# Neighbourhood attention: key and query buffers that live through both images, a first quad loaded inside the convolution, three products, and weighted sums in three parts

## The chip, the cores and the metric

The kernel runs on one core of a Trainium2 chip. Its time is the device time of one execution in microseconds (us). TensorE is called PE below, VectorE DVE, ScalarE ACT, GpSimd POOL and SyncE SP. SP and POOL also issue the transfers that the text speaks of; a "q" behind an engine's name means its instruction sequencer.

## What is computed

Two images of 128 channels and 48 x 48 pixels go through a neighbourhood-attention layer, an out-convolution, a second attention layer over tokens and a mixture of experts. The change touches the first layer alone, which is in the reference:

```python
h = group_norm(x, gn_w, gn_b)
qkv = conv3x3(h, qkv_w, qkv_b)
q, k, v = ...                       # 8 heads of 16 channels
q = cosine_scale(q, scale); k = cosine_scale(k, scale)
kw = k[:, ih][:, :, :, iw]          # 7 x 7 neighbours of each pixel, clipped at the border
logits = jnp.einsum('bxynd,bxiyjnd->bxynij', q, kw)
a = softmax(logits over the 49 neighbours)
o = jnp.einsum('bxynij,bxiyjnd->bxynd', a, vw)
y = conv3x3(o, out_w, out_b) + skip
```

## The kernel before

`build_program` runs the stages one after the other. For each of the two images it calls `conv_stage` and then `near_stage`; `out_conv_stage` and the second layer follow. Each stage is a block in which every engine has its own instruction list, and at a block's end all engines meet at a barrier before the next block begins.

An image is cut into 6 bands of 8 rows (384 pixels). `conv_stage` convolves v, q and k band by band: 27 matmuls for each (9 taps, three products of high and low parts). ACT squares q and k, PE sums the squares of a head, ACT takes the root, DVE the reciprocal and the scaled value (`normed`), ACT rounds it to a high part (`hi`, L382) and DVE computes the rest (`lo`, L414). SP stores the four results of a band to `qk_store` in DRAM (L334). PE, ACT and DVE each write band 0 out and loop over bands 1 to 5 with `Fori`. At its end SP waits until all stores have landed.

`near_stage` handles 8 heads as 2 quads of 4. Its matmuls read `k_aug` and `q_aug` (tiles `n_k` and `n_q`), with 104 partitions: four slices of 16 rows per head (key parts high, low, high, low; query parts high, high, low, low, so that one matmul sums four products), and 40 mask rows (row and column classes) that make far pairs very negative. SP loads the key slices and POOL the query slices, 12 transfers each per quad (3 chunks of two bands by 4 slices; L510), the second quad's once the scores that read the old chunk are done. The masks come in at the stage's start into `probs` (L515, L516), and ACT (L613) and DVE (L651) round them into the buffers.

The work goes in steps: one step is one band of keys of one quad, 12 steps an image. In a step PE computes the scores of the 4 heads (`scores`, L541, into the two banks of `n_sc` in turn), ACT takes the exponentials into `n_p` (L636, or L639 and L640 for the narrow first and last band), and one step later PE multiplies them with v (`weighted`, L553, into `n_ob`: the rest of the band above, the part that the band above's keys give to this one, and the band's own part). When a band's sum is complete, ACT copies it to `n_ohi` (`split`, L621), DVE computes `n_olo` (L658), PE gathers numerator and denominator from both (`gather`, L579, into `n_nd`), and DVE takes the reciprocal (L661) and the product (L663). PE's order in a step is: scores of head 0, then of head 1, all of `weighted` for the step before, scores of heads 2 and 3, gather. PE issues in order, so that the next step's scores stand behind the gather.

Of the kernel before, what the change touches and what calls it, by code (L numbers as in the profile page):

```python
# [38 lines left out]
AUG = 4 * D0 + ROWCLS + COLCLS  # L39
# [76 lines left out]
def build_program(nc, x, prm, consts, kmask, qmask, onehot, qkv_w, out_w, w_head, w_v, w_o, rel_bias,  # L116
                  w_gate, w1, w3, w2, b3, qk_store, lut, bias_store, max_store, v_store, out):
    nc.disable_value_cache = True
    with ExitStack() as whole:
# [16 lines left out]
        with ExitStack() as layer0:  # L136
            o = sb("o", [P, IMGS, TOK], F32, layer0)
            with ExitStack() as qkv_ctx:
                cw_hi = sb("cw_hi", [P, TAPS, 3 * P], F32R, qkv_ctx)
                cw_lo = sb("cw_lo", [P, TAPS, 3 * P], F32R, qkv_ctx)  # L140
                v_keys = sb("v_keys", [P, TILES, H0, 2 * D0], F32, qkv_ctx)
                conv = ConvSems(sem)
                near = NearSems(sem)
                for img in range(IMGS):
                    conv_stage(env, conv, img, qkv_w, cw_hi, cw_lo, qk_store, v_keys)
                    near_stage(env, near, img, kmask, qmask, qk_store, v_keys, o)
            out_conv_stage(env, out_w, o)
# [124 lines left out]
class ConvSems:  # L272
    def __init__(self, sem):
# [14 lines left out]
        self.stored = [sem(f"c_stored{c}") for c in range(NCH)]  # L288


def conv_stage(env, S, img, qkv_w, w_hi, w_lo, qk_store, v_keys):
# [6 lines left out]
    with ExitStack() as ctx:  # L298
        qk = {n: sb(f"c_{n}{img}", [P, TOK], F32R, ctx) for n in ("q_hi", "q_lo", "k_hi", "k_lo")}
        w_f = sb(f"cw_f{img}", [P, TAPS, 3 * P], F32, ctx) if img == 0 else None  # L300
        h_f = sb(f"ch_f{img}", [P, TOK], F32, ctx)
# [4 lines left out]
               for b in "qk" for n in ("biased", "square", "root", "recip", "normed")}  # L306
# [20 lines left out]
        def _(sp):  # L327
            for g in range(3 if img == 0 else 0):
                sp.dma_start(w_f[:, g * GT:(g + 1) * GT, :], qkv_w[:, g * GT:(g + 1) * GT, :]).then_inc(S.w_in[g], 16)
            for n in range(BANDS):  # L330
                for i, b in enumerate("kq"):
                    sp.wait_ge(S.lo[b], done + n + 1)
                    for j, part in enumerate(("hi", "lo")):
                        sp.dma_start(qk_store[i, j, :, band_cols(n)], qk[f"{b}_{part}"][:, band_cols(n)].bitcast(F32))\  # L334
                          .then_inc(S.stored[n * BAND // CHUNK], 16)
            for c in range(NCH):
                sp.wait_ge(S.stored[c], 16 * 8 * (img + 1))

        @block.gpsimd
        def _(pool):  # L340
            pool.memset(h_hi[:, :, :].bitcast(F32), 0.0).then_inc(S.zeroed, 1)
            pool.memset(h_lo[:, :, :].bitcast(F32), 0.0).then_inc(S.zeroed, 1)
            pool.memset(v_keys[:, :, :, D0:2 * D0], 1.0).then_inc(S.zeroed, 1)

        @block.scalar
        def _(act):
            for b in range(BANDS):
                act.activation(h_f[:, band_cols(b)], t[:, img, band_cols(b)], ACT.Identity,
# [8 lines left out]
                act.activation(rows(h_hi, b), by_rows(h_f[:, band_cols(b)]), ACT.Copy).then_inc(S.h_hi, 1)  # L357
            def one_band(n):
# [5 lines left out]
                for b in "qk":  # L364
# [7 lines left out]
                    act.wait_ge(S.ssq[b], done + n)  # L372
# [7 lines left out]
                for b in "qk":  # L380
                    act.wait_ge(S.normed[b], done + n + 1)
                    act.activation(qk[b + "_hi"][:, bass.ds(n * BAND, BAND)], tmp["normed" + b][:, :],  # L382
                                   ACT.Copy).then_inc(S.hi[b], 1)

            one_band(0)
            with act.Fori(1, BANDS) as n:
                one_band(n)

        @block.vector
        def _(dve):  # L390
            for b in range(BANDS):
# [6 lines left out]
                dve.tensor_tensor(rows(h_lo, b), by_rows(h_f[:, band_cols(b)]), rows(h_hi, b).bitcast(F32),  # L398
                                  ALU.subtract).then_inc(S.h_lo, 1 if b < BANDS - 1 else 2)
            dve.wait_ge(S.zeroed, 3 * img + 3)  # L400
            def one_band(n):
# [10 lines left out]
                for b in "qk":  # L412
                    dve.wait_ge(S.hi[b], done + n + 1)
                    dve.tensor_tensor(qk[b + "_lo"][:, bass.ds(n * BAND, BAND)], tmp["normed" + b][:, :],  # L414
                                      qk[b + "_hi"][:, bass.ds(n * BAND, BAND)].bitcast(F32),
                                      ALU.subtract).then_inc(S.lo[b], 1)

            one_band(0)
            with dve.Fori(1, BANDS) as n:
                one_band(n)  # L420
# [45 lines left out]
class NearSems:  # L466
    def __init__(self, sem):
        self.mask_in = [sem("n_kmask_in"), sem("n_qmask_in")]
        self.masked = [sem("n_kmasked"), sem("n_qmasked")]
# [6 lines left out]
def near_stage(env, S, img, kmask, qmask, qk_store, v_keys, o):  # L476
# [5 lines left out]
    with ExitStack() as ctx:  # L482
        k_aug = sb(f"n_k{img}", [AUG, QUAD, TOK], F32R, ctx)
        q_aug = sb(f"n_q{img}", [AUG, QUAD, TOK], F32R, ctx)
# [8 lines left out]
        mask_rows = slice(4 * D0, AUG)  # L493

        mask_f = probs[:, :, :].rearrange("p a b -> p (a b)")
        aug = (k_aug, q_aug)

        def stage(eng, which):

            parts = (0, 1, 0, 1) if which == 0 else (0, 0, 1, 1)  # L500
            for quad in range(QUADS):
                for ch in range(NCH):
                    if quad:

                        last = min(2 * ch + 2, BANDS - 1)
                        eng.wait_ge(S.scores, ((q0 + quad - 1) * BANDS + last) * QUAD + QUAD)
                    tokens = slice(ch * CHUNK, (ch + 1) * CHUNK)
                    for r, part in enumerate(parts):
                        heads = qk_store[which, part, quad * QUAD * D0:(quad + 1) * QUAD * D0, tokens]
                        eng.dma_start(aug[which][r * D0:(r + 1) * D0, :, tokens].bitcast(F32),  # L510
                                      heads.rearrange("(s d) n -> d s n", d=D0)).then_inc(S.staged[which][ch], 16)

        @block.sync
        def _(sp):
            sp.dma_start(mask_f[mask_rows, 0:TOK], kmask).then_inc(S.mask_in[0], 16)  # L515
            sp.dma_start(mask_f[mask_rows, TOK:2 * TOK], qmask).then_inc(S.mask_in[1], 16)  # L516
            stage(sp, 0)

        @block.gpsimd
        def _(pool):  # L520
            stage(pool, 1)
# [8 lines left out]
        def _(pe):  # L530
            def scores(gq, kb, s):
                unit = (gq * BANDS + kb) * QUAD + s
                if gq == q0 and kb == 0:
                    pe.wait_ge(S.masked[0], QUAD * img + s + 1)
                    pe.wait_ge(S.masked[1], QUAD * img + s + 1)
# [9 lines left out]
            def add_weighted(quad, kb, qb, start, stop):  # L545
# [3 lines left out]
                for j, (col, end) in enumerate(QCOL):  # L549
# [9 lines left out]
            def weighted(gq, kb):  # L559
                quad, n = gq - q0, gq * BANDS + kb  # L560
                pe.wait_ge(S.exp, n * QUAD + QUAD + 1)
                if kb:
                    add_weighted(quad, kb, kb - 1, False, True).then_inc(S.out, 1)
                if n >= 2:
                    pe.wait_ge(S.o_lo, n - 1)
                if kb:
                    add_weighted(quad, kb - 1, kb, True, False)
                mm = add_weighted(quad, kb, kb, kb == 0, kb == BANDS - 1)
                if kb == BANDS - 1:
                    mm.then_inc(S.out, 1)  # L570
# [13 lines left out]
            for g in range(STEPS):  # L584
                gq, kb = band_at(g)
                if kb == 0 or kb % 2 == 1 and kb + 1 < BANDS:
                    ch = (kb + 1) // 2
                    for which in range(2):
                        pe.wait_ge(S.staged[which][ch], 16 * 4 * (gq + 1))
                for s in range(QUAD):  # L590
# [12 lines left out]
            weighted(*band_at(STEPS - 1))  # L603
# [4 lines left out]
        def _(act):  # L608
            if img == 0:
                act.sem_inc(S.exp, 1)  # L610
            act.wait_ge(S.mask_in[0], 16 * (img + 1))
            for s in range(QUAD):
                act.activation(k_aug[mask_rows, s, :], mask_f[mask_rows, 0:TOK], ACT.Copy).then_inc(S.masked[0], 1)  # L613
            act.wait_ge(S.masked[0], QUAD * (img + 1))
            act.wait_ge(S.masked[1], QUAD * (img + 1))

# [6 lines left out]
            for g in range(STEPS):  # L623
# [5 lines left out]
                for s in range(QUAD):  # L629
# [12 lines left out]
                    if s >= 2 and due:  # L642
# [5 lines left out]
        def _(dve):  # L648
            dve.wait_ge(S.mask_in[1], 16 * (img + 1))
            for s in range(QUAD):  # L650
# [1325 lines left out]
```

## Time and profile before

| | us |
|---|---|
| median of 3 runs | 3182.85 (3176.22 to 3191.7) |
| the profiled execution's own time | 3195.6 |
| its span, first to last instruction | 3193.8 |
| PE busy | 2758.7 (86%) |
| DVE busy | 2019.5 (63%) |
| ACT busy | 1464.2 (46%) |
| POOL busy | 278.2 (9%) |

The profiled execution is the one that the rows below come from. The stages follow each other: the convolution of image 0 ends on PE at 137.6 us of the span and its neighbourhood attention runs to 290; image 1 has 290 to 404 and 404 to 556; all that comes behind takes from 556 to 3194. Each engine's busy time is an average over these stages, so that a stage is read by its own rows.

### The profile page before, as it was taken

How to read it: one execution, taken by the hardware profiler on the slowest of the kernel's cores; microseconds unless marked ns; L12 is line 12 of the kernel's file. 1: busy time of each engine (PE TensorE's matmuls, PEld its weight loads, DVE VectorE, ACT ScalarE, POOL GpSimd, SP SyncE). 2: the span in 40 equal slices, each digit the busy share in tenths (PEclk: the TensorE clock that was granted, in tenths of full speed). 3: DMA queues.
4: the chain of work that ended last, by engine and by line, in shares of the span. 5: the costliest groups of instructions: out<-in, count | busy, mean ns of one | idle time of the engine just before them, and what ended most of it. 6: DMA issues, size and time to landing. Idle time of an engine off the chain costs nothing. (4 is left out here: it accounts for less than half of the span.)

```text
span 3193.8 us, 52156 instructions
## 1 busy us (share of the span) xinstructions
PE 2758.7 (86%) x16268; PEld 1866.3 (58%) x16268; DVE 2019.5 (63%) x3853; ACT 1464.2 (46%) x2357; POOL 278.2 (9%) x332
## 2 busy tenths in 40 slices
PE   6657936867999999999999999999999987999999
PEld 5646925743555555555555555455455466888888
DVE  4423424146766676676776777676677647777777
ACT  2244234142444444444444454444444445555555
POOL 0000010030000000000000000000000002111111
PEclk9867966976999999999999999999999977999999
DMA  2280163060000000000000000000000000000000
GB/s 78 58 108 3 50 98 42 11 208 19 3 11 13 12 5 11 12 5 11 13 3 11 13 3 11 14 11 5 11 11 1 1 1 3 3 5 5 5 5 6
DMA packets 112856, 71.75 MB, mean 22 GB/s; under 512 B 80129, under 2 KB 106561, under 8 KB 111849
## 3 DMA queue, kind: packets, MB, share of 16 engines
q1 hardware_dynamic: 110056, 59.14, 8.3%
q0 software_dynamic: 2304, 9.44, 2.3%
q8 instruction: 122, 2.00, 0.4%
q14 instruction: 86, 0.70, 0.2%
q10 hardware_dynamic: 288, 0.48, 0.0%
HBM read 47.67 MB, written 21.36 MB: 22 GB/s over the span
## 5 line engine op out<-in xcount | busy, mean ns | idle before, releaser
L1445 ACT ACTIVATE a_p<-a_s,a_bias_s 128x768 f32<-128x768 f32 (+1 forms) x912 | 743.3, 864 | 719.9 <-PE a_s L1329 478.4
L1514 DVE TENSOR_REDUCE a_tm<-a_m 128x6 f32<-128x768 f32 x864 | 826.5, 957 | 234.7 <-PE a_m L1313 221.1
L1339 PE MATMUL a_o<-a_p,a_v 128*64 128x384 f32 x3456 | 668.3, 503 | 0.3 <-ACT a_p L1445 0.3
L1313 PE MATMUL a_m<-a_k_hl,a_q_hh 64*128 64x384 f32 x1728 | 349.7, 401 | 126.4 <-DVE a_tm L1514 108.9
L1324 PE MATMUL a_s<-a_q_hh,a_k_hl 128*128 128x384 f32 x1728 | 414.7, 357 | 8.5 <-issue 7.3
L1313 PEld LDWEIGHTS a_m<-a_k_hl,a_q_hh 64*128 64x128 f32 x1728 | 164.8, 187 | 405.6 <-DVE a_tm L1514 393.2
L1339 PEld LDWEIGHTS a_o<-a_p,a_v 128*64 128x64 f32 x3456 | 206.3, 136 | 253.7 <-issue 242.3
L1324 PEld LDWEIGHTS a_s<-a_q_hh,a_k_hl 128*128 128x128 f32 x1728 | 290.9, 190 | 73.3 <-issue 59.2
L1329 PE MATMUL a_s<-a_q_lm,a_k_hl 64*128 64x384 f32 x1728 | 281.9, 395 | 0.0
L1294 POOL TENSOR_TENSOR tok<-tok,a_ho 128x384 f32<-128x384 f32 x96 | 96.3, 1003 | 1789.4 <-DVE a_ho L1551 1789.4
L1824 DVE SCALAR_TENSOR_TENSOR e_wf<-e_g_ps,e_b,e_wf 128x384 f32<-128x384 f32 x288 | 177.9, 618 | 112.1 <-ACT e_wf L1784 85.9
L1784 ACT ACTIVATE e_wf<-e_h_ps 128x384 f32<-128x384 f32 x288 | 141.6, 492 | 224.3 <-PE e_h_ps L1746 224.3
L1510 DVE TENSOR_TENSOR a_m<-a_m,a_bias_m 128x128 f32<-128x128 f32 (+2 forms) x640 | 130.0, 244 | 140.7 <-PE a_m L1313 136.0
L1830 DVE TENSOR_TENSOR e_alo<-e_wf,e_ahi 128x384 fp32r<-128x384 f32 x288 | 213.3, 741 | 0.0
L1329 PEld LDWEIGHTS a_s<-a_q_lm,a_k_hl 64*128 64x128 f32 x1728 | 133.4, 186 | 121.1 <-issue 121.1
L1483 DVE SCALAR_TENSOR_TENSOR a_s<-a_bias_s,a_s 128x155 f32<-128x155 f32 (+2 forms) x448 | 136.8, 359 | 61.2 <-PE a_s L1329 60.7
L541 PE MATMUL n_sc<-n_q,n_k 104*128 104x280 f32 (+3 forms) x352 | 74.4, 367 | 99.9 <-DMA n_k<-qk_store 91.7
L1791 ACT ACTIVATE e_ahi<-e_wf 128x384 fp32r<-128x384 f32 x288 | 148.8, 517 | 0.4 <-DVE e_wf L1824 0.4
L1869 POOL TENSOR_TENSOR t<-t,e_wf 128x384 f32 (+1 forms) x96 | 97.6, 1017 | 449.5 <-DVE e_wf L1838 449.5
L541 PEld LDWEIGHTS n_sc<-n_q,n_k 104*128 104x128 f32 x352 | 65.4, 259 | 112.0 <-DMA n_k<-qk_store 93.4
L1759 PE MATMUL e_z_ps<-e_ahi,e_whi 128*128 128x384 f32 x288 | 107.3, 372 | 25.3 <-DVE e_alo L1830 25.3
L1428 ACT ACTIVATE a_k_hl<-a_x,cst 128x384 fp32r<-128x384 f32 x96 | 55.8, 581 | 145.7 <-PE a_x L1306 145.7
(232 smaller groups left out, 4102.5 us busy)
## 6 DMA issues: line engine op xcount, KB each, us to landing
n_q<-qk_store POOLq DMA_DIRECT2D x48, 192.0 KB, 14.8
n_k<-qk_store SPq DMA_DIRECT2D x48, 192.0 KB, 15.6
v_store<-v_sb SPq DMA_DIRECT2D x6, 1152.0 KB, 5.2
a_v<-v_store SPq DMA_DIRECT2D x16, 432.0 KB, 4.1
e_wf<-w SPq DMA_DIRECT2D x3, 1536.0 KB, 9.8
a_q_lm<-max_store SPq DMA_DIRECT2D x192, 1.5 KB
t<-x SPq DMA_DIRECT2D x2, 1152.0 KB, 8.0
qk_store<-c_k_hi SPq DMA_DIRECT2D x12, 192.0 KB, 1.9
```

The lines of the kernel that those rows point to most:

```text
L541: mm = pe.matmul(sc[:, s % 2, bank, at:at + n * (end - col)], k_aug[:, s, tile * TILE:(tile + 1) * TILE], q[:, row:row + n, col:end], star ...
L1313: mm = pe.matmul(m_ps[:, k, 0:BAND], q_hh[b][rows(k), tile(qt)], every_other(k_hl[b], k, group), start=True, stop=True)
L1324: pe.matmul(s_ps[:, 2 * (g % 2) + k, 0:BAND], k_hl[a][:, tile(2 * j + k)], q_hh[a][:, chunk(c)], start=True, stop=False)
L1329: mm = pe.matmul(s_ps[:, 2 * (g % 2) + k, 0:BAND], k_hl[a][rows(k), tile(2 * j + k)], q_lm[a][rows(k), chunk(c)], start=False, stop=True)
L1339: mm = pe.matmul(o_ps[k * HALF:(k + 1) * HALF, 0, 0:BAND], vh[a][:, 2 * j + k, :], probs[:, 2 * ring(a, g) + k, :], start=(j == 0), stop=( ...
L1445: ins = act.activation(probs[:, 2 * ring(a, g) + first:2 * ring(a, g) + last, :], s_ps[:, 2 * (g % 2) + first:2 * (g % 2) + last, 0:BAND], ...
L1483: dve.scalar_tensor_tensor(sc, bias_s[a][:, u0:u0 + near[1] - near[0]], bias_s[a][:, side:side + 1], sc, ALU.subtract, ALU.add).then_inc(s ...
L1514: dve.tensor_reduce(to, m_ps[:, :, 0:BAND].rearrange("p b (t x) -> p b t x", x=TILE), AX.X, ALU.max).then_inc(s["max_read"], 1)
L1784: act.activation(silu[:, i % 2, :], h_ps[:, i % 2, 0:BAND], ACT.Silu).then_inc(s["silu"], 1)
L1791: act.activation(a_hi[:, i % A_RING, :], a_f[:, i % A_RING, :], ACT.Copy).then_inc(s["hi"], 1)
L1824: dve.scalar_tensor_tensor(a_f[:, i % A_RING, :], g_ps[:, i % 2, 0:BAND], b3_sb[:, i:i + 1], silu[:, i % 2, :], ALU.add, ALU.mult).then_in ...
L1830: dve.tensor_tensor(a_lo[:, i % A_RING, :], a_f[:, i % A_RING, :], a_hi[:, i % A_RING, :].bitcast(F32), ALU.subtract).then_inc(s["lo"], 1)
```

## The change

- `k_aug` and `q_aug` are allocated once for both images. They have three slices instead of four (key high, low, high; query high, high, low): the product of the two low parts is no longer added, which is a change of the arithmetic in the last bits. They have 88 partitions.
- The mask rows are filled once: POOL copies both masks in DRAM to a new `mask_store` and from there with 8 transfers into the buffers, during the first convolution. ACT's and DVE's mask copies are gone.
- The first quad of each image is loaded inside `conv_stage`: after each odd band SP (keys) and POOL (queries) wait until the stores of two bands have landed and issue that chunk's 3 transfers each. `near_stage` loads only the second quad, as before but with 3 slices.
- To make room, the high and low parts and the normalised input hold two bands in turn instead of the image, the root is written over the square, and the float weights lie in `o`. This adds waits: ACT's and DVE's writes of band n wait for the stores of band n-2, and ACT's normalisation of band b for DVE's low part of band b-2.
- ACT's and DVE's convolution loops are written out. PE keeps its `Fori`.
- `weighted` is cut in three parts, which stand behind the scores of heads 1, 2 and 3. ACT's `split` stands behind the exponential of head 3, where one band is due (with two due, behind heads 2 and 3, as before).

```diff
+PARTS = ((0, 1, 0), (0, 0, 1))
+MASK_ROW = 3 * D0
+AUG = MASK_ROW + ROWCLS + COLCLS
...
+                k_aug = sb("n_k", [AUG, QUAD, TOK], F32R, qkv_ctx)
+                q_aug = sb("n_q", [AUG, QUAD, TOK], F32R, qkv_ctx)
...
+def load_heads(eng, S, qk_store, aug, which, quad, ch):
+    tokens = slice(ch * CHUNK, (ch + 1) * CHUNK)
+    for r, part in enumerate(PARTS[which]):
+        heads = qk_store[which, part, quad * QUAD * D0:(quad + 1) * QUAD * D0, tokens]
+        eng.dma_start(aug[which][r * D0:(r + 1) * D0, :, tokens].bitcast(F32),
+                      heads.rearrange("(s d) n -> d s n", d=D0)).then_inc(S.staged[which][ch], 16)
...
-            for c in range(NCH):
-                sp.wait_ge(S.stored[c], 16 * 8 * (img + 1))
+                if n % 2:
+                    for of in (n - 1, n):
+                        sp.wait_ge(S.stored[of], 16 * 4 * (img + 1))
+                    load_heads(sp, NS, qk_store, aug, 0, 0, n // 2)
...
+            if img == 0:
+                for which, mask in enumerate(masks):
+                    pool.dma_start(mask_store[which], mask).then_inc(NS.mask_in, 16)
+                pool.wait_ge(NS.mask_in, 32)
+                for which in range(2):
+                    for s in range(QUAD):
+                        pool.dma_start(aug[which][MASK_ROW:AUG, s, :].bitcast(F32), mask_store[which]).then_inc(NS.masked, 16)
+            for ch in range(NCH):
+                for of in (2 * ch, 2 * ch + 1):
+                    pool.wait_ge(S.stored[of], 16 * 4 * (img + 1))
+                load_heads(pool, NS, qk_store, aug, 1, 0, ch)
...
+                    if n >= 2:
+                        act.wait_ge(S.stored[n - 2], 16 * 4 * (img + 1))
+                    act.activation(qk[b + "_hi"][:, n % 2, :], tmp["normed" + b][:, :],
...
-                    if s == 1 and g:
+                    if s and g:
                         before, kb_before = band_at(g - 1)
-                        weighted(before, kb_before)
+                        weighted(before, kb_before, s - 1)
...
-                    if s >= 2 and due:
+                    if s == 2 and len(due) == 2 or s == 3 and due:
                         split(*due.pop(0))
```

On PE, step 2 of the first quad of image 0, from the last scores of head 1 to the gather, before (`n_sc` scores, `n_ob` weighted sums, `n_nd` gather):

```order
L541 MATMUL n_sc<-n_q,n_k 128x280
L553 MATMUL n_ob<-n_p,v_keys 32x3x20 x4
L553 MATMUL n_ob<-n_p,v_keys 32x3x22 x4
L553 MATMUL n_ob<-n_p,v_keys 32x3x20 x8
L553 MATMUL n_ob<-n_p,v_keys 32x3x22 x4
L553 MATMUL n_ob<-n_p,v_keys 32x3x20 x4
L553 MATMUL n_ob<-n_p,v_keys 32x8x20 x4
L553 MATMUL n_ob<-n_p,v_keys 32x8x22 x4
L553 MATMUL n_ob<-n_p,v_keys 32x8x20 x4
L541 MATMUL n_sc<-n_q,n_k 128x280
L541 MATMUL n_sc<-n_q,n_k 128x154 x2
L541 MATMUL n_sc<-n_q,n_k 128x280 x2
```

The same place after the change, up to the end of head 3's scores:

```order
L569 MATMUL n_ob<-n_p,v_keys 32x3x20 x4
L556 MATMUL n_sc<-n_q,n_k 128x280
L556 MATMUL n_sc<-n_q,n_k 128x154 x2
L556 MATMUL n_sc<-n_q,n_k 128x280
L569 MATMUL n_ob<-n_p,v_keys 32x3x20 x4
L569 MATMUL n_ob<-n_p,v_keys 32x3x22 x4
L569 MATMUL n_ob<-n_p,v_keys 32x3x20 x4
L569 MATMUL n_ob<-n_p,v_keys 32x8x20 x4
L556 MATMUL n_sc<-n_q,n_k 128x280
L556 MATMUL n_sc<-n_q,n_k 128x154 x2
L556 MATMUL n_sc<-n_q,n_k 128x280
```

Behind head 1 now stand 12 of the 36 matmuls, behind head 2 another 16, and behind head 3 the last 8, followed by the gather.

On SP, the end of image 0's convolution and the start of its attention, before (`c_` tiles are the convolution's results):

```order
L334 DMA qk_store<-c_k_hi 128x384 [waits c_lo_k]
L334 DMA qk_store<-c_k_lo 128x384
L334 DMA qk_store<-c_q_hi 128x384 [waits c_lo_q]
L334 DMA qk_store<-c_q_lo 128x384
L298 UNCONDITIONAL_BRANCH [waits c_stored2,c_stored1,c_stored0]
L513 UNCONDITIONAL_BRANCH [waits barrier_Pool_Activation_PE_DVE_SP_release]
L515 DMA n_p<-kmask 40x2304
L516 DMA n_p<-qmask 40x2304
L510 DMA n_k<-qk_store 16x4x768 x12
```

And after:

```order
L350 DMA qk_store<-c_k_hi 128x384 [waits c_lo_k]
L350 DMA qk_store<-c_k_lo 128x384
L350 DMA qk_store<-c_q_hi 128x384 [waits c_lo_q]
L350 DMA qk_store<-c_q_lo 128x384
L301 DMA n_k<-qk_store 16x4x768 [waits c_stored5,c_stored4]
L301 DMA n_k<-qk_store 16x4x768 x2
L312 UNCONDITIONAL_BRANCH
L531 UNCONDITIONAL_BRANCH [waits barrier_Pool_Activation_PE_DVE_SP_release]
```

The transfers of the first quad's keys have moved from behind the barrier to ahead of it; only the last 3 of 9 stand between the last stores and the barrier. On ACT the table load for the exponential, which stood on the first scores (`[waits n_scores,n_qmasked]`), carries no wait of its own any more.

## Rows read from the trace of the kernel before

**Rows 1.** Windows: us, busy PE, PEld, DVE, ACT, POOL, clock, DMA share, GB/s.

```profile
173.40:188.20 14.80, 3.44 (x12) 2.79 (x12) 0.00 (x0) 4.99 (x9) 0.00 (x0) 0.50 1.00 130
188.20:290.40 102.20, 74.06 (x980) 60.62 (x980) 43.43 (x36) 45.90 (x68) 6.06 (x12) 0.72 0.36 50
```

**Rows 2.** Timeline of PE, both images: start, duration, engine, operation, [idle before <-releaser].

```profile
173.42 1.62 PE L541 MATMUL n_sc<-n_q,n_k 104*128 104x220 f32 x6 [35.81 <-DMA n_k<-qk_store]
176.93 1.82 PE L541 MATMUL n_sc<-n_q,n_k 104*128 104x220 f32 x6 [1.89 <-ACT n_p L640]
188.21 2.15 PE L541 MATMUL n_sc<-n_q,n_k 104*128 104x280 f32 x8 [9.46 <-DMA n_k<-qk_store]
...
442.75 1.62 PE L541 MATMUL n_sc<-n_q,n_k 104*128 104x220 f32 x6 [38.58 <-DMA n_k<-qk_store]
...
455.91 2.16 PE L541 MATMUL n_sc<-n_q,n_k 104*128 104x280 f32 x8 [7.83 <-DMA n_k<-qk_store]
```

**Rows 3.** Timeline of SP, POOL and ACT around the stage's start.

```profile
146.22 0.46 SPq L334 DMA_DIRECT2D qk_store<-c_q_lo  x1
148.82 0.37 SPq L515 DMA_DIRECT2D n_p<-kmask  x1
...
149.38 6.26 POOL L510 DMA_DIRECT2D n_q<-qk_store  x12 [121.22 <-POOLq L298]
...
174.51 1.28 ACT L639 ACT_TABLE_LOAD   x1 [12.36 <-PE n_sc L541]
```

**Rows 4.** Timeline of PE and ACT: a step at the full clock.

```profile
252.83 0.45 PE L579 MATMUL n_nd<-n_ohi,cst_r 128*128 128x384 f32 x1 [1.56 <-DVE n_olo L658]
...
253.63 1.14 PE L541 MATMUL n_sc<-n_q,n_k 104*128 104x280 f32 x8
254.70 1.70 PE L553 MATMUL n_ob<-n_p,v_keys 128*32 128x60 f32 x72
256.33 1.24 PE L541 MATMUL n_sc<-n_q,n_k 104*128 104x280 f32 x8
259.13 0.69 PE L579 MATMUL n_nd<-n_ohi,cst_r 128*128 128x384 f32 x1 [1.56 <-DVE n_olo L658]
...
257.12 0.98 ACT L636 ACTIVATE n_p<-n_sc,hscale 128x868 f32<-128x868 f32 x1 [0.94 <-PE n_sc L541]
258.00 0.48 ACT L621 ACTIVATE n_ohi<-n_ob 128x384 fp32r<-128x384 f32 x1
```

**Rows 5.** Timeline of PE: the next step, mostly at the half clock.

```profile
260.57 1.99 PE L541 MATMUL n_sc<-n_q,n_k 104*128 104x280 f32 x8
265.55 1.39 PE L541 MATMUL n_sc<-n_q,n_k 104*128 104x280 f32 x8
268.50 0.44 PE L579 MATMUL n_nd<-n_ohi,cst_r 128*128 128x384 f32 x1 [1.57 <-DVE n_olo L658]
```

**Rows 6.** Page, costliest groups: matmuls over 128 and over 64 partitions.

```profile
L1324 PE MATMUL a_s<-a_q_hh,a_k_hl 128*128 128x384 f32 x1728 | 414.7, 357 | 8.5 <-issue 7.3
...
L1329 PE MATMUL a_s<-a_q_lm,a_k_hl 64*128 64x384 f32 x1728 | 281.9, 395 | 0.0
```

**Rows 7.** Timeline of PE: a turn of the convolution's loop; a stall during loads.

```profile
119.57 0.91 PE L440 MATMUL c_ssq_k<-c_square_k,cst 128*128 128x384 f32 x2 [0.50 <-ACT c_square_k L373]
120.25 0.44 PE L431 MATMUL c_acc_v<-ch_hi,cw_hi 128*128 x1
...
232.28 1.41 PE L541 MATMUL n_sc<-n_q,n_k 104*128 104x242 f32 x5 [2.69 <-issue]
```

**Rows 8.** ACT rounds bands 3 and 4; SP stores band 3; line 510's landing.

```profile
106.21 0.52 ACT L382 ACTIVATE c_q_hi<-c_normed_q 128x384 f32 x1 [2.25 <-DVE c_normed_q L410]
...
123.35 0.53 ACT L382 ACTIVATE c_q_hi<-c_normed_q 128x384 f32 x1 [2.25 <-DVE c_normed_q L410]
...
110.61 0.32 SPq L334 DMA_DIRECT2D qk_store<-c_k_hi  x1
...
DMA to landing us min/median/max: 3.5/14.8/38.1
```

More of the change, by code:

```diff
@@ L356, in _ @@
                 act.wait_ge(S.h_f, done + b + 1)
-                act.activation(rows(h_hi, b), by_rows(h_f[:, band_cols(b)]), ACT.Copy).then_inc(S.h_hi, 1)
+                act.activation(rows(h_hi, b), by_rows(h_f[:, b % 2, :]), ACT.Copy).then_inc(S.h_hi, 1)
             def one_band(n):
@@ L492, in near_stage, with load_next @@
         block = ctx.enter_context(nc.Block())
[L493 to L501, printed above, removed]
-                for ch in range(NCH):
[L503 to L511, printed above, removed]
+        def load_next(eng, which):
+            for quad in range(1, QUADS):
+                for ch in range(NCH):
+                    last = min(2 * ch + 2, BANDS - 1)
+                    eng.wait_ge(S.scores, ((q0 + quad - 1) * BANDS + last) * QUAD + QUAD)
+                    load_heads(eng, S, qk_store, (k_aug, q_aug), which, quad, ch)
         @block.sync
         def _(sp):
-            sp.dma_start(mask_f[mask_rows, 0:TOK], kmask).then_inc(S.mask_in[0], 16)
-            sp.dma_start(mask_f[mask_rows, TOK:2 * TOK], qmask).then_inc(S.mask_in[1], 16)
-            stage(sp, 0)
+            load_next(sp, 0)
         @block.gpsimd
         def _(pool):
-            stage(pool, 1)
+            load_next(pool, 1)
         def band_at(g):
@@ L543, in scores, with add_weighted @@
                 mm.then_inc(S.scores, 1)
-            def add_weighted(quad, kb, qb, start, stop):
+            def add_weighted(quad, kb, qb, start, stop, tiles=range(NJ)):
                 row = max(q_rows(kb)[0], qb * BROWS)
                 n = min(q_rows(kb)[1], (qb + 1) * BROWS) - row
-                for j, (col, end) in enumerate(QCOL):
+                for j in tiles:
+                    col, end = QCOL[j]
                     at = tile_at(kb, j, row)
@@ L557, in add_weighted, with weighted @@
                 return mm
-            def weighted(gq, kb):
+            def weighted(gq, kb, third):
                 quad, n = gq - q0, gq * BANDS + kb
[L561 to L570, printed above, removed]
+                if third == 0:
+                    pe.wait_ge(S.exp, n * QUAD + QUAD + 1)
+                    if kb:
+                        add_weighted(quad, kb, kb - 1, False, True).then_inc(S.out, 1)
+                elif third == 1:
+                    if n >= 2:
+                        pe.wait_ge(S.o_lo, n - 1)
+                    if kb:
+                        add_weighted(quad, kb - 1, kb, True, False)
+                    add_weighted(quad, kb, kb, kb == 0, False, (0,))
+                else:
+                    mm = add_weighted(quad, kb, kb, False, kb == BANDS - 1, (1, 2))
+                    if kb == BANDS - 1:
+                        mm.then_inc(S.out, 1)
             def gather(gq, qb):
@@ L602, in _ @@
                 gather(*late.pop(0))
-            weighted(*band_at(STEPS - 1))
+            for third in range(3):
+                weighted(*band_at(STEPS - 1), third)
             for qb in completed(BANDS - 1):
@@ L610, in _ @@
                 act.sem_inc(S.exp, 1)
[L611 to L615, printed above, removed]
             def split(gq, qb):
```

65 lines of the change are left out of this document (31 added, 34 removed).

## The prediction

> **What bounds the kernel now.** I read the busy time by stage first, then PE's timeline across the two stage boundaries, then single steps. Behind 556 us the program is untouched, so that the sum is made in the first two convolutions and neighbourhood attentions. The convolution is PE's own work; its ten loop turns leave no gap on PE: the last sum of squares of a band starts at 119.57 and lasts 0.91, and the next band's first matmul stands at 120.25 [rows 7].
>
> Between convolution and attention PE stands still. In image 0 it waits 35.81 us for the key transfers, until 173.42, so that its last matmul ended at 137.61; after the first band's scores it waits another 9.46 us for the second chunk, until 188.21. Image 1 has the same with 38.58 and 7.83 [rows 2]. Meanwhile the 16 DMA engines are full (share 1.00, 130 GB/s) [rows 1]. This is one wait for 24 transfers of 192 KB, all issued behind the barrier: SP's first instruction there stands at 148.82, POOL's at 149.38 [rows 3]. Of the 35.81 us, 11.2 belong to the convolution's tail on ACT, DVE and the stores (137.61 to 148.82), and 24.6 to the loads.
>
> From 188 on the stage is a chain through all engines, with PE's clock at a mean of 0.72 [rows 1]. In the step at the full clock PE has done heads 2 and 3 at 257.57 (256.33 and 1.24) and stands until 259.13, as the gather needs DVE's low part, which needs ACT's `split` behind the exponential of head 2 [rows 4]. The next step's scores stand behind that gather.
>
> **Part by part: the loads.** After the change the last stores of an image land as before, and SP and POOL then issue 3 transfers each ahead of the barrier. POOL needs 6.26/12 = 0.52 us for one [rows 3], so 1.56 us; SP works beside it. All engines pass the barrier that much later, at 148.82 + 1.56 = 150.4, and with 0.2 us for PE's own waits the first scores start at 150.6. The chunk that these need was stored two bands and more ago. Gain in image 0: 173.42 - 150.6 = 22.8 us. In image 1 the convolution ends at 442.75 - 38.58 = 404.17; the same 13.0 us tail gives 417.2, a gain of 25.6. The second wait goes too, but PE would still wait some 0.2 us for an exponential: 9.46 + 7.83 - 0.4 = 16.9. Together **-65.3 us**.
>
> What is late next: the third chunk, issued at 149 to 150. Six transfers are 1.18 MB, 9.1 us at the 130 GB/s of [rows 1], so about 159. It is read in step 3. Step 0 takes about 4 us from 150.6, and steps 1 and 2 together at least two full-clock steps of 6.3 us (252.83 to 259.13 [rows 4]): 167. The cover is 8 us; without it this much would come back per image.
>
> **The masks.** ACT's and DVE's copying was hidden behind the loads: PE's wait ended with a transfer of `n_k`, and ACT stood 12.36 us between its copies and the first scores [rows 2, 3]. Nothing by itself. The successors, 10 transfers of 360 KB on POOL's queue, are 3.7 MB or 28 us at the same rate, beside the convolution of the first two bands. POOL's own wait for them holds up only its first chunk, which can't start before band 1 is stored (110.61 - 2 x 17.14 = 76 us; the band period is 123.35 - 106.21 = 17.14 [rows 8]). Cost nothing.
>
> **The table load.** ACT's load for the exponential, 1.28 us, began behind the first scores [rows 3]. It now carries no wait and runs beside them: -1.2 us an image, **-2.4**.
>
> **Three products.** PE's matmuls span 88 partitions instead of 104. The second layer has both shapes with the same 384 columns: 357 ns over 128 partitions and 395 over 64 [rows 6]. Fewer rows bring no shorter matmul: 0. The transfers are a quarter fewer; for the second quad they were hidden.
>
> **The step.** At the full clock a head's scores take (254.70 - 253.63)/2 = 0.54 us and `weighted` 256.33 - 254.70 = 1.63 [rows 4]. By columns (each three-row product 186 per head, the own band 496, of 868) the parts are 0.35, 0.65 and 0.63. From scores to exponential it is 257.12 - 256.33 = 0.79, and an exponential takes 0.98. Counted from the step's first scores, head 2's were at 2.70 and the gather 2.80 later, at 5.50. Now head 2 waits for its bank: 0.79 + 0.98 = 1.77, head 3 starts at 1.77 + 0.54 + 0.65 = 2.96, and as `split` stands behind head 3, the gather comes 2.80 after that, at 5.76: **0.26 later**. At the half clock head 2 started at 265.55 - 260.57 = 4.98 and the gather 2.95 behind it [rows 5]. The pair of heads takes 1.99, the sums 4.98 - 1.99 = 2.99, in parts 0.64, 1.19 and 1.16. Head 3 now starts at 1.99 + 0.64 + 1.00 + 1.19 = 4.82: **0.16 earlier**. With a clock of 0.72 between 0.5 and 1, 44% of the time is at full: 0.44 x 0.26 - 0.56 x 0.16 = 0.02 a step, so nothing. Not in the trace is the cost of changing twice more between scores and sums ahead of head 3. A pair of heads lasts 1.24 us and the work behind such a pair starts after 1.07, so 0.17 is the most that a change can lay bare; less than nothing it can't be, as the same matmuls run. With 8 steps an image that have one band due, this is 0 to 16 x 0.34 = 5.4 us; I take **+2**, since at the full clock head 2 waits anyway. The step at the change of quads still splits behind head 2, which now comes about 1 us earlier: **-2** for both images.
>
> **Waits that are added.** ACT's rounding of band n now waits for the stores of band n-2. Band 3's was at 106.21, and band 1's stores were issued at about 76.3, so they have 29.9 us to land; the last stores of the image took 148.82 - 146.22 = 2.6, barrier included [rows 3, 8]. Behind ACT's wait stand the next band's v, q and k, for which PE would wait. The wait for DVE's low part is one of 0.6 us work two bands back. Nothing. The written-out loops add instructions to ACT and DVE, not to PE. The entry into the attention is new in one respect: the third chunk is still moving. PE once lost 2.69 us for no wait of the program's while loads ran [rows 7]. I take +1 an image, between 0 and 2.7: **+2**.
>
> A rule of the Trainium skill bears on this ("Runtime: NRT & Kernel Launch", section on instruction fetch): a taken branch to code outside the buffered pages needs a DMA fetch before execution goes on. PE's loop turn without a gap disagrees for this loop as long as the DMA engines are nearly idle; by the rule, turns during loads would pay.
>
> **Sum:** -65.3 - 2.4 + 2 - 2 + 2 = -65.7 us. The profiled execution's 3195.6 (span 3193.8 and 1.8 around it) becomes 3130. It was 12.8 above the median of 3182.85; the waits are no part of that spread, so the median becomes **3117**.
>
> **Rivals.** (A) The granted clock keeps to its lower level of 1.2 GHz in attention, for the sums are now spread and PE's waits with them. PE's 74.06 us at 0.72 would be 106.6 at 0.5 [rows 1], at most 32.6 an image: 3117 + 65 = 3182, no change. For it: the shortest wait at the gather is 1.5 us and a second of 0.35 is new. Against: PE works nearly as much per step as before. (B) The clock rises, as 22 us of standing are gone: at most 74.06 x 0.28 = 20.7 an image; half of that gives 3096. (C) PE's loop turns stall when they fall into a chunk's transfer. Band 3's stores start at 110.6, its loads run from about 114 to 124, and the turn is at 120 [rows 7, 8]: two turns of each convolution, 4 x 2.69 = 11 us, 3128. For it the stall in [rows 7], against it the loop's short code; the rule above speaks for it. (D) Slower: the loads share the 16 engines with the stores, and a store that lands late stops ACT and, through it, PE. It decides from 29.9 us of landing; a landing of 42 us would cost 12.1 us in each of 8 gated bands, 97: 3214. The longest landing in the trace is 38.1 [rows 8], with 24 transfers in the queues; now 6 stand there, 9 us' worth, and are gone before the next band's stores. The skill ("DMA: Bandwidth & Descriptors", "Issuing engines are not separate DMA queues") says that transfers of all issuing engines end on the same 16 engines and interleave, which is the condition of this case; the full share in [rows 1], with SP and POOL both issuing, agrees. (E) The change doesn't do it: the first scores still wait, for queries that stand behind the masks on POOL's queue or for a barrier that waits for landings; the gain falls to a few us, 3175.
>
> **Chances.** The forecast has 0.70. Its own bounds are 3117 - 4 (no change-over, no stall) and 3117 + 7 (5.4 instead of 2 twice), and 8 us of spread to either side as in the runs: 3105 to 3132. B 0.09, C 0.10, A 0.05, E 0.03, D 0.03. For 8 in 10 the range takes in B's half and C with its spread: 3097 to 3140. About 0.5%, 16 us, is what a measurement of this kernel can tell from no change. Forecast, B, C and a part of A (0.02) are faster by more: 0.91; the rest of A and E are within: 0.06; D slower: 0.03.
>
> **What would show it.** PE's wait at the first scores should be about 13 us, and that at the second band's gone; ACT's table load should end before or with the first scores; the gather's wait should follow the exponential of head 3, with steps of 6.4 to 6.6 us at the full clock and 9.2 at the half; the convolutions should take what they took. A wait for `n_k` or `n_q` anywhere in steps 0 to 3, a clock well off 0.72 or gaps at PE's loop turns would prove the sum wrong.

## The result, and the profile after

The changed kernel takes 3174.62 us in the median (3170.77 to 3179.25, 15 runs) against 3185.72 for the kernel before on the same chip (3176.22 to 3191.93, 15 runs): a ratio of 0.9964 (0.9955 to 0.9974). That is 11 us, where 66 were predicted, and inside the 0.5% that the prediction calls no change. The profiled executions took 3195.6 before and 3177.2 after; the first lies 9.9 above its median, the second 2.6, so that their 18.4 us of difference stand for 18.4 - 9.9 + 2.6 = 11.1.

The timeline of PE after the change, with the rows that answer to [rows 2, 4, 5] (last bracket: idle before, and its releaser):

```profile
160.03 1.59 PE L556 MATMUL n_sc<-n_q,n_k 88*128 88x220 f32 x6 [22.59 <-ACTq L632]
162.13 1.85 PE L556 MATMUL n_sc<-n_q,n_k 88*128 88x220 f32 x6 [0.51 <-ACT n_p L656]
164.27 2.12 PE L556 MATMUL n_sc<-n_q,n_k 88*128 88x280 f32 x8 [0.29 <-ACT n_p L656]
...
179.68 0.69 PE L600 MATMUL n_nd<-n_ohi,cst_r 128*128 128x384 f32 x1 [0.77 <-DVE n_olo L671]
...
181.13 1.99 PE L556 MATMUL n_sc<-n_q,n_k 88*128 88x280 f32 x8
183.05 0.85 PE L569 MATMUL n_ob<-n_p,v_keys 128*32 128x60 f32 x24
183.83 1.26 PE L556 MATMUL n_sc<-n_q,n_k 88*128 88x280 f32 x4
185.02 1.38 PE L569 MATMUL n_ob<-n_p,v_keys 128*32 128x60 f32 x32
186.33 1.26 PE L556 MATMUL n_sc<-n_q,n_k 88*128 88x280 f32 x4
187.53 1.35 PE L569 MATMUL n_ob<-n_p,v_keys 128*32 128x176 f32 x16
189.64 0.69 PE L600 MATMUL n_nd<-n_ohi,cst_r 128*128 128x384 f32 x1 [0.77 <-DVE n_olo L671]
...
413.09 1.59 PE L556 MATMUL n_sc<-n_q,n_k 88*128 88x220 f32 x6 [23.13 <-PEq L312]
```

The 35.81 and 38.58 us of standing between convolution and attention have become 22.59 and 23.13, and the second wait, for the next band's keys, is gone: 0.29 and no transfer. A step, from gather to gather, is 189.64 - 179.68 = 9.96 us, and its first pair of scores takes 1.99, as in the half-clock step of [rows 5].

The windows of the stages (us, busy PE, PEld, DVE, ACT, POOL with the number of instructions in brackets, clock, DMA share, GB/s): first the kernel before, its two attentions and the second convolution,

```profile
173.40:287.80 114.40, 77.51 (x992) 63.40 (x992) 40.87 (x35) 50.89 (x77) 6.06 (x12) 0.69 0.45 61
442.70:553.90 111.20, 76.72 (x992) 63.17 (x992) 40.81 (x35) 50.90 (x77) 6.07 (x12) 0.70 0.46 61
297.80:404.20 106.40, 102.56 (x528) 96.06 (x528) 42.55 (x41) 31.70 (x59) 0.00 (x0) 0.97 0.10 37
```

then the same stages after the change:

```profile
160.00:274.20 114.20, 98.14 (x992) 73.98 (x992) 40.83 (x35) 51.58 (x77) 4.56 (x9) 0.56 0.22 32
413.10:531.60 118.50, 103.74 (x992) 78.14 (x992) 40.84 (x35) 51.87 (x77) 4.55 (x9) 0.50 0.23 31
284.00:389.70 105.70, 102.04 (x528) 95.91 (x528) 42.46 (x42) 31.93 (x60) 3.03 (x6) 0.97 0.27 60
```

The attention, from first scores to last gather, has not become shorter although it lost its waits: 114.4 + 111.2 = 225.6 us before, 114.2 + 118.5 = 232.7 after. PE is busy 201.9 us in the two stages instead of 154.2 with the same 992 matmuls each, so that its busy time grew by 47.7 us while its standing shrank by 40.6 (from 71.4 to 30.8), and the granted clock is 0.56 and 0.50 instead of 0.69 and 0.70: in the second image it is the lower level of 1.2 GHz almost throughout. The convolution is what it was, 105.7 against 106.4, with the loads and masks beside it.

So the first scores to the last gather lost 7.1 us, the pauses ahead of them gained 35.81 + 38.58 - 22.59 - 23.13 = 28.7, and the convolution 0.7. Together that is 22.3, of which 18.4 show in the whole executions: 3.9 were given back, nearly all of them behind the last gather (2643.4 us from there to the end, against 2639.9 before), which is less than the spread of the runs.

The timeline of SP, POOL and ACT around the stage's start and in the step shown, which answers to [rows 3, 4]:

```profile
148.00 1.26 SPq L301 DMA_DIRECT2D n_k<-qk_store  x3
148.49 1.52 POOL L301 DMA_DIRECT2D n_q<-qk_store  x3 [32.76 <-DMA qk_store<-c_q_lo]
159.80 1.28 ACT L655 ACT_TABLE_LOAD   x1 [15.95 <-PEq L312]
...
187.63 0.98 ACT L652 ACTIVATE n_p<-n_sc,hscale 128x868 f32<-128x868 f32 x1 [1.52 <-PE n_sc L556]
188.52 0.48 ACT L637 ACTIVATE n_ohi<-n_ob 128x384 fp32r<-128x384 f32 x1
```

And the transfers of 148 to 162 us by queue (what, engine, operation, count, KB each, median us from issue to landing):

```profile
n_k<-qk_store SPq DMA_DIRECT2D x3, 192.0 KB, 4.7
n_q<-qk_store POOLq DMA_DIRECT2D x3, 192.0 KB, 8.8
```

SP has issued its last transfer at 149.26 and POOL at 150.01, but ACT's first instruction behind the barrier stands at 159.80. What lies between shows on the line that closes the convolution's block, L312, where every engine ends its list with a `DRAIN` (how often, shortest/median/longest in ns, first and last start in us):

```profile
L312 SPq DRAIN  x2: 122/122/122, 149.3 to 401.7; - x2
L312 POOLq DRAIN  x2: 10132/10320/10509, 149.4 to 401.8; - x2
```

SP's takes 0.12 us with transfers of its own in flight. POOL's starts at 149.4 and takes 10.1 us, to 159.5, which is about the time that POOL's last transfer needs to land, and all engines pass the barrier behind it.

### The profile page after: what moved, and what is told of

Same layout as the page of the kernel before. It is cut to its first block and busy times, and to the rows that moved or that the text cites. A ratio compares the mean times of both kernels' runs of the same rounds, so it can differ in the third digit from the quotient of the medians.

```text
span 3175.0 us, 51910 instructions
## 1 busy us (share of the span) xinstructions
PE 2805.6 (88%) x16268; PEld 1892.0 (60%) x16268; DVE 2009.3 (63%) x3845; ACT 1449.9 (46%) x2349; POOL 277.3 (9%) x330
## 5 line engine op out<-in xcount | busy, mean ns | idle before, releaser
L1337 PE MATMUL a_s<-a_q_hh,a_k_hl 128*128 128x384 f32 x1728 | 414.9, 357 | 11.8 <-issue 10.6
L556 PE MATMUL n_sc<-n_q,n_k 88*128 88x280 f32 (+3 forms) x352 | 98.4, 439 | 48.2 <-PEq L312 23.1
L556 PEld LDWEIGHTS n_sc<-n_q,n_k 88*128 88x128 f32 x352 | 83.0, 320 | 66.6 <-issue 51.9
```

Source lines behind the costliest of these rows:

```text
L556: mm = pe.matmul(sc[:, s % 2, bank, at:at + n * (end - col)], k_aug[:, s, tile * TILE:(tile + 1) * TILE], q[:, row:row + n, col:end], star ...
L1337: pe.matmul(s_ps[:, 2 * (g % 2) + k, 0:BAND], k_hl[a][:, tile(2 * j + k)], q_hh[a][:, chunk(c)], start=True, stop=False)
```

## The experiments

Theory A says that POOL can't leave the block until its own transfers have landed, so that the third chunk of queries holds up the barrier. Theory B says that the sums in three parts (called spread) and the later `split` keep PE's clock at its lower level. The rivals were that the barrier waits for every transfer in flight, that the three products (88 partitions) cause the lower clock, and that the sums alone or the split alone do. The table gives all runs; the ratio is to the kernel before on the same chip, gap is PE's wait ahead of the first scores, attention the time from there to the last gather, and clock the mean granted clock of that stretch (0.5 and 1 are its two levels, 1.2 and 2.4 GHz), the last three for image 0 / image 1 in one profiled execution.

| kernel | median us | ratio | gap | attention | clock |
|---|---|---|---|---|---|
| the change | 3174.62 | 0.9964 | 22.6 / 23.1 | 114.2 / 118.5 | 0.56 / 0.50 |
| e1 last chunk by SP | 3140.79 | 0.9865 (0.9837 to 0.9892) | 13.9 / 13.8 | 109.6 / 98.6 | 0.62 / 0.76 |
| e2 sums whole, split behind head 2 | 3156.5 | 0.9903 (0.9885 to 0.992) | 22.8 / 22.7 | 106.5 / 103.7 | 0.68 / 0.70 |
| e3 before, with the new steps | 3200.19 | 1.0046 (1.0024 to 1.0068) | 35.8 / 38.8 | 121.8 / 106.8 | 0.63 / 0.74 |
| e4 four products | 3168.92 | 0.9945 (0.9924 to 0.9966) | 26.4 / 26.1 | 99.8 / 100.1 | 0.77 / 0.76 |
| e5 three parts, split behind head 2 | 3131.32 | 0.9829 (0.9812 to 0.9845) | 22.7 / 22.5 | 93.7 / 87.1 | 0.70 / 0.75 |
| e6 e5 and e1 | 3112.68 | 0.9768 (0.9751 to 0.9784) | 13.9 / 13.8 | 93.4 / 90.4 | 0.70 / 0.73 |
| e7 e2 and e1 | 3134.25 | 0.9837 (0.9816 to 0.9858) | 13.9 / 13.8 | 105.1 / 99.0 | 0.68 / 0.74 |
| e8 e4 and e1 | 3136.29 | 0.9847 (0.9829 to 0.9865) | 14.8 / 14.7 | 100.7 / 101.4 | 0.75 / 0.75 |
| e9 sums whole, split behind head 3 | 3178.2 | 0.9965 (0.9952 to 0.9978) | 22.9 / 22.9 | 117.3 / 117.4 | 0.67 / 0.67 |
| e10 e1, SP waits for landing | 3173.15 | 0.9957 (0.9942 to 0.9971) | 22.9 / 22.1 | 114.0 / 110.9 | 0.57 / 0.61 |

**e1: SP issues the last three query transfers, on a semaphore of their own that PE waits for ahead of the third chunk.**

```diff
+                    if n == BANDS - 1:
+                        load_heads(sp, NS, qk_store, aug, 1, 0, n // 2, NS.from_sp)
...
-            for ch in range(NCH):
+            for ch in range(NCH - 1):
                 for of in (2 * ch, 2 * ch + 1):
```

> The changed kernel, but the third chunk's three query transfers of each image's first quad are issued by SP and not by POOL, on a semaphore of their own; the transfers themselves still run across the stage's boundary. Theory (POOL can't pass the stage's barrier before its own transfers have landed): first scores at 152 instead of 160 us, 13 to 16 us after the convolution's last matmul instead of 22.6, and 14 to 19 us less than the changed kernel's 3174.6 in all. Rival (the barrier waits for landings on any queue, SP's too): first scores again 22 us or more after the last matmul, no gain. In both the clock of the attention stays near 0.55.

The timeline of SP and PE in e1, with a step of image 1, from gather to gather, at the upper clock level:

```profile
147.45 1.26 SPq L301 DMA_DIRECT2D n_k<-qk_store  x3
148.75 1.36 SPq L301 DMA_DIRECT2D n_q<-qk_store  x3
...
150.81 1.59 PE L558 MATMUL n_sc<-n_q,n_k 88*128 88x220 f32 x6 [13.91 <-ACTq L637]
...
409.85 0.44 PE L602 MATMUL n_nd<-n_ohi,cst_r 128*128 128x384 f32 x1 [0.82 <-DVE n_olo L676]
...
410.65 1.14 PE L558 MATMUL n_sc<-n_q,n_k 88*128 88x280 f32 x8
...
413.80 0.75 PE L558 MATMUL n_sc<-n_q,n_k 88*128 88x280 f32 x4
...
416.60 0.44 PE L602 MATMUL n_nd<-n_ohi,cst_r 128*128 128x384 f32 x1 [1.34 <-DVE n_olo L676]
```

And its transfers of 145 to 165 us, with the two `DRAIN`s of the block's end:

```profile
n_q<-qk_store SPq DMA_DIRECT2D x3, 192.0 KB, 8.3
...
L312 POOLq DRAIN  x2: 9778/10112/10446, 114.5 to 353.7; - x2
L312 SPq DRAIN  x2: 122/122/122, 150.2 to 389.6; - x2
```

SP ends its issues at 150.11 and PE begins at 150.81, with the transfers still some 7 us from landing, while POOL's `DRAIN` now stands behind its second chunk, from 114.5 to 125.0, and holds up nobody: a transfer that SP has issued does not hold the barrier, one that POOL has issued does. That is theory A, against the rival of all transfers: 22.59 - 13.91 + 23.13 - 13.78 = 18.0 us. The kernel gained 34 where 14 to 19 were expected, the other 16 in the attention itself, whose clock came out at 0.62 and 0.76 instead of near 0.55, with nothing changed in its steps. The step at the upper level is 416.60 - 409.85 = 6.75 us.

**e2: the sums in one piece behind head 1 and the split behind head 2, as before.**

```diff
-                    if s and g:
+                    if s == 1 and g:
...
-                        weighted(before, kb_before, s - 1)
+                        for third in range(3):
+                            weighted(before, kb_before, third)
...
-                    if s == 2 and len(due) == 2 or s == 3 and due:
+                    if s >= 2 and due:
```

> The changed kernel, but the weighted sums stand in one run behind head 1's scores again and ACT's split behind heads 2 and 3, as before; three products, loads and masks stay changed. Theory (spreading the sums between the heads keeps TensorE's granted clock at its lower level): the attention's mean clock rises from 0.56 to about 0.72, its stage shortens from 114 and 118 us to about 97, and the time falls by 25 to 40 us to about 3140. Rival (the 88 partitions of three products, or the start without a pause, keep it low): the clock stays near 0.55 and the time within 8 us of 3175.

18 us faster than the change, the clock back at 0.68 and 0.70, the gap as in the change. The steps of the change cost time, as B says, but less than the 25 to 40 us expected: the stages take 106.5 and 103.7 us, not about 97. Of the two differences in the steps, this run does not tell which one costs.

**e3: the kernel before with three parts and the later split.** The edit is the change's `weighted`, its call and its condition for `split`, put into the kernel before.

> The kernel before with the sums in three parts and the later split alone; four products, and loads and masks as before. Theory (spread sums hold the clock low): the attention's clock falls from 0.73 to about 0.56 and the kernel is 25 to 45 us slower than before, 3210 to 3230. Rival (partitions or loads are the cause): clock near 0.7 and a time within 8 us of 3185.

Slower, but by 11 us in the medians (3189.13 before on that chip; 15 by the ratio) and not by 25 or more, with a clock of 0.63 and 0.74. The new steps alone do not force the lower level: in this kernel they had it in part of the stage.

**e4: four products again.**

```diff
-PARTS = ((0, 1, 0), (0, 0, 1))
-MASK_ROW = 3 * D0
+PARTS = ((0, 1, 0, 1), (0, 0, 1, 1))
+MASK_ROW = 4 * D0
```

> The changed kernel with four products again (104 partitions, four transfers a chunk). Theory (spread sums hold the clock low, the partitions do nothing): clock near 0.56 as with three products; the third chunk's eight transfers take about 12 us instead of 9, so that the barrier is 3 us later in each image: 3178 to 3184. Rival (fewer partitions keep the clock low): clock near 0.72 and a time of 3140 to 3155.

A surprise: the clock was 0.77 and 0.76 in the profiled execution (3151.4 us), the fastest of its 6 runs; the slowest took 3176, as long as the change. With nothing changed between these runs, the clock of the whole run lay between 0.929 and 0.943. The gap grew to 26.4, as POOL's four transfers land in 10.6 us and its `DRAIN` takes 13.3 to 13.5, which is A's sign again. That the same steps rise here speaks for the partitions, or for chance; e8 was made to tell.

**e5 and e6: three parts, but the split behind head 2; then with e1's edit.**

```diff
-                    if s == 2 and len(due) == 2 or s == 3 and due:
+                    if s >= 2 and due:
```

> The changed kernel, but ACT's split of a finished band stands behind head 2's exponential again; sums stay in three parts. What the low clock needs is PE's wait ahead of each gather: with the split one exponential earlier the low part is there before PE has done head 3 and the last third, so that PE has no wait in a step. Theory (the later split makes the wait, and with it steps of 9.96 us that stay at 1.2 GHz): steps of 9.1 us at the lower level, then a rise to the upper one and steps of 5.2 to 5.6 us; each attention takes 85 to 95 us instead of 114 and 118, and the time is 3120 to 3135. Rival (the spread of the sums itself holds the clock, whatever the wait): steps of 9.1 us throughout and 3155 to 3165.

> Both repairs: the split behind head 2, and the third chunk's queries issued by SP. If the two causes are apart, the gains add: 17 to 19 us below the kernel with the split alone, 3100 to 3118, and faster than both kernels by over 2%. If SP's transfers beside the first steps or the shorter pause disturb the steps, less than 10 us below it.

e5 is 43 us faster than the change by one line, and e6 is another 18.6 faster: A's pause and the late split are two separate costs, and they add. The spread sums are still there in both, with clocks of 0.70 to 0.75, so that they alone do not keep the clock low. In image 0 of e5 one whole step still takes 9.13 us at the lower level though PE has no wait in it; the next ones rise to the upper level. e6, 3112.68 (3112.03 to 3114.61), beats both kernels, 0.9768 of the time before. The timeline of PE in a step of e6 at the upper level:

```profile
398.11 0.44 PE L602 MATMUL n_nd<-n_ohi,cst_r 128*128 128x384 f32 x1
...
398.91 1.13 PE L558 MATMUL n_sc<-n_q,n_k 88*128 88x280 f32 x8
399.98 0.53 PE L571 MATMUL n_ob<-n_p,v_keys 128*32 128x60 f32 x24
400.64 0.75 PE L558 MATMUL n_sc<-n_q,n_k 88*128 88x280 f32 x4
401.32 0.80 PE L571 MATMUL n_ob<-n_p,v_keys 128*32 128x60 f32 x32
402.05 0.75 PE L558 MATMUL n_sc<-n_q,n_k 88*128 88x280 f32 x4
402.74 0.78 PE L571 MATMUL n_ob<-n_p,v_keys 128*32 128x176 f32 x16
403.45 0.44 PE L602 MATMUL n_nd<-n_ohi,cst_r 128*128 128x384 f32 x1
```

No wait is left: the third part of the sums lies between head 3's scores and the gather and covers ACT's split and DVE's low part. The step takes 5.34 us, against 6.30 before [rows 4] and 6.75 in e1. Splitting behind head 3 gives that cover away.

**e7 and e8: e2's and e4's steps with e1's edit.**

> Sums in one run and the split as before, and the third chunk's queries issued by SP: what the change is without its third part and with the barrier repaired. Theory: 3156.5 - 18 = 3138, steps mixed between 6.3 and 9.4 us as in the kernel before, attention clock near 0.7. If the third chunk by SP lifted the clock of the attention by itself (it came with 0.62 and 0.76 and 16 us more than the barrier accounts for), 3120 to 3128.

> Third chunk by SP as in the first experiment, with four products (104 partitions). Same starts of the stages, so that only the partitions differ. Theory (the partitions are not what moves the clock; starts and luck are): 3133 to 3150 as with three products, attention clocks of 0.6 to 0.77. Rival (more partitions lift the clock): clock 0.76 or more in both images in every run, 3120 to 3132 with a narrow spread.

e7 is 22 us below e2, 17.9 of them the pause once more. e8 (3130.32 to 3142.36) and e1 (3133.66 to 3149.2) differ by less than their spread, at clocks of 0.75 / 0.75 and 0.62 / 0.76; that the number of partitions decides on the clock is not shown.

**e9: the sums whole, the split behind head 3.**

```diff
-                    if s and g:
+                    if s == 1 and g:
...
-                        weighted(before, kb_before, s - 1)
+                        for third in range(3):
+                            weighted(before, kb_before, third)
```

> The changed kernel with the sums in one run, and ACT's split behind head 3 as the change has it: the fourth cell beside the changed kernel (three parts, head 3), the second experiment (one run, head 2) and the fifth (three parts, head 2). Theory (the late split is what costs, with either form of the sums): the gather comes one exponential, about 0.9 us, later in each of 16 steps than in the second experiment, 3156.5 + 14 = 3168 to 3176, with the clock near 0.65. Rival (late split and three parts cost only together): 3152 to 3160.

The run is a little slower than the 3168 to 3176 expected from the late split alone, and far from its rival's 3152 to 3160. Two gathers on the timeline of PE in e9, a step apart:

```profile
189.06 0.69 PE L600 MATMUL n_nd<-n_ohi,cst_r 128*128 128x384 f32 x1 [2.44 <-DVE n_olo L672]
...
199.30 0.69 PE L600 MATMUL n_nd<-n_ohi,cst_r 128*128 128x384 f32 x1 [2.44 <-DVE n_olo L672]
```

Here the step is 10.24 us, as nothing but the gather is left behind head 3 and PE stands for 2.44. With e2, e5 and the change:

| | split behind head 2 | split behind head 3 |
|---|---|---|
| sums whole | 3156.5 (e2) | 3178.2 (e9) |
| sums in three parts | 3131.3 (e5) | 3174.6 (the change) |

The late split costs 22 us with whole sums and 43 with three parts; three parts gain 25 with the early split and 4 with the late one. These medians come from several chips; by the ratios to the kernel before the last gain is nothing (0.9965 and 0.9964). The late split is the harm, the three parts are a gain that it undoes.

**e10: e1, but SP waits for its query transfers before it leaves the block.**

```diff
+                        sp.wait_ge(NS.from_sp, 16 * 3 * (img + 1))
```

> The first experiment's kernel (three parts, split behind head 3, third chunk by SP), but SP waits at the end of the convolution until the third chunk's queries have landed. This puts the barrier's delay back without POOL: first scores at 157 to 160 us, a pause of 20 to 23 us on PE. It tells why the changed kernel stayed at the low clock in all its runs while the first experiment did not, though their steps are the same. Theory A (the longer pause, or a start with quiet DMA queues, keeps the clock low): 3168 to 3178, attention clock 0.50 to 0.58, a narrow spread. Theory B (neither; the moment at which a step meets the clock's decisions differs with each program): 3150 to 3166 and clocks of 0.6 and more in some images.

The pause is back, 22.9 and 22.1, and the time with it: 32 us above e1, of which the pauses are 22.9 - 13.9 + 22.1 - 13.8 = 17.3. So the wait for landing makes the pause, whichever engine waits. The rest of the loss went with the clock, 0.57 and 0.61, in image 0 about as low as in the change. That a longer pause brings the lower level is what this run suggests, but image 1 and the wide spread (3163.5 to 3182.0) leave it unsettled.

## Why the prediction was wrong, step by step

**The barrier.** The step that failed is "All engines pass the barrier that much later, at 148.82 + 1.56 = 150.4". It counted POOL's issues and not their landing. All engines pass at 159.8, 9.4 later, and of the 48.4 us forecast for the two pauses 28.7 came: 19.7 short. With SP as the issuer the forecast holds to 0.9 us (gaps of 13.9 and 13.8 in e1 where "about 13" was to be seen; that the first scores start at 150.81, where 150.6 was predicted, is closer only because this convolution ended 0.7 earlier). That is a part of rival E, which named "a barrier that waits for landings" and had a chance of 0.03; its 3175 fits the result only by accident, since the clock supplied the other half of the loss. The rule cited in D, that transfers run on the same 16 engines whichever engine issued them (the Trainium skill, "DMA: Bandwidth & Descriptors", "Issuing engines are not separate DMA queues"), is about the transfers, and there these runs agree: 8.8 and 8.3 us to landing from POOL and from SP. For the program the choice is still worth 9 us at a block's end.

**The step and the clock.** The step that failed is "With a clock of 0.72 between 0.5 and 1, 44% of the time is at full: 0.44 x 0.26 - 0.56 x 0.16 = 0.02 a step, so nothing". It fails at both levels and in the weight.

- At the lower level a step was to be 0.16 earlier, 9.2 us, and is 9.96. Head 3's scores start 186.33 - 181.13 = 5.20 behind the step's first, not 4.82: the added changes between scores and sums would account for the 0.38, where the term had bounded them by 0.34 and left about 0.1 a step. And the gather comes 3.31 behind head 3, not 2.95: the 2.95 was taken from [rows 5], whose step ends at the upper level (gather 0.44), while here all of it runs at the lower one (gather 0.69). The two errors, 0.74, make 9.21 into 9.95.
- At the upper level it is 6.75 instead of 6.56, 0.45 above the kernel before. Here the gather comes 416.60 - 413.80 = 2.80 behind head 3, as forecast; head 3 itself starts 413.80 - 410.65 = 3.15 behind the step's first scores, not 2.96.
- The clock of 0.72 was carried over as if it were the stage's own. It fell to 0.56 and 0.50. Rival A, with its end at 3182 for a clock of 0.5, named this outcome with a chance of 0.05, and about its size: 106.6 us of busy PE at 0.5 from the second band on, where the whole stage of image 1 has 103.7. Its reason, that the sums are spread, is not borne out, as e5 spreads them and has 0.70 and 0.75. The reason against it, "PE works nearly as much per step as before", does not decide either: in the step shown PE stands for 0.77 us of 9.96 and stays at the lower level.

The attention lost 7.1 us where the second waits, the table load, the split of the quads and the stall at the entry were to give 16.9 + 2.4 - 2 + 2 - 2 = 17.3: 24.4 short. With the barrier's 19.7 that is 44.1 of the profiled executions' shortfall, 65.7 - 18.4 = 47.3; the other 3.2 are the 3.9 given back elsewhere, less 0.7 of the convolution. That e6, with both costs taken out, comes to 3112.68 and so near the 3117 forecast does not bear the sum out: its step of 5.34 us without a wait stands in no term of it.

**What held.** The second wait is gone and the table load, at 159.80, runs beside the first scores: the second group of scores starts 2.10 us behind the first, not 3.51 as before. Three products make no shorter matmul: eight of a pair of heads take 1.99 at the lower level, as in [rows 5]. The third chunk is covered: in e1, where it lands latest against the scores, PE's waits in the stage are for `n_olo` (16.7 us in 11 waits) and for exponentials of the first bands (1.6), none for a transfer. The convolution pays nothing for loads and masks, 105.7 against 106.4, so that rivals C and D did not happen; the rule on branches that C leaned on (the Trainium skill, "Runtime: NRT & Kernel Launch", section on instruction fetch) is for targets outside the buffered pages, and no turn of this loop shows such a stall, loads or not.

**What stays open.** The same steps ran at 0.56 and 0.50 in the change, at 0.62 and 0.76 in e1 and at 0.77 and 0.76 in e4. The mean clock of a whole run was 0.924 to 0.930 in all 15 runs of the change and 0.934 to 0.940 in e1; some 0.003 of that is the longer pause itself (an estimate: 18 us at 0.5 in 3140). The pause ahead of the stage and the partitions are both under suspicion, and no run settles either. A long pause alone does not force the lower level: e4 has the longest of the changed kernels, and its six runs lie between 0.929 and 0.943. So it is shown that the late split costs time, but not why the change in particular stayed at the lower level.

## What to carry to other kernels

Where a block ends with transfers that nobody in that block needs, let SP issue them: POOL stood at the end until its own had landed, and all engines with it. A conversion that feeds the next gather belongs ahead of the last piece of matmul work, not behind it; cutting the work into pieces paid here only where one of them was left as its cover. A stage's mean clock is a result and not a constant: when a change touches a stage's steps or its start, price each step at both levels from rows that lie wholly at one level, and give the lower level a real chance.

## What the runs showed of the hardware that was not expected

- POOL's transfers hold the engine at the block's end until they have landed (8.8 us here, in a `DRAIN` of 10.1; 10.6 with four of them, in one of 13.5); SP's do not (8.3 us in flight, a `DRAIN` of 0.12, passed within 0.7 us of the last issue).
- PE can stay at its lower clock level while it stands only 0.77 us in 9.96, and the same list of PE's instructions in this stage can run at 0.50 or 0.76 in kernels that differ elsewhere (image 1 of the change and of e1).
- e10's pauses, 17.3 us longer than e1's over both images, went with a loss of 32 us.
